# A decoder layer: three PSUM banks for the score units, output transposes in place, and a new order of a turn's first quarter

**Profile.** One profiled execution on the slowest core, in us unless ns is written; L12 is line 12 of the kernel. 1 busy time (PEld: TensorE's weight loads), 2 busy tenths in 40 slices (PEclk: granted clock), 3 DMA queues, 4 the chain that ended last, 5 costly groups with the idle time before them and its releaser, 6 DMA issues. The chain is left out here.

```text
span 188.9 us, 4477 instructions
## 1 busy us (share of the span) xinstructions
PE 162.6 (86%) x1429; PEld 87.2 (46%) x1429; DVE 133.5 (71%) x523; ACT 104.7 (55%) x211; POOL 90.6 (48%) x186
## 2 busy tenths in 40 slices
PE   7899799999999999999998976998873879999960
PEld 2375376434344444444453344667753324444540
DVE  1775599888797979797564469788377749798620
ACT  3155757484857666666658342566543325576650
POOL 6283046544435343444355424487840478734342
PEclk9999999999999999999999999999985599999995
DMA  4997683504040413000000389111110033310000
GB/s 126 266 252 236 145 196 117 153 5 125 10 122 24 106 36 95 2 2 5 0 2 5 76 382 421 65 55 33 57 56 31 26 85 82 100 36 14 31 21 12
DMA packets 10835, 17.06 MB, mean 90 GB/s; under 512 B 1858, under 2 KB 8900, under 8 KB 10556
## 3 DMA queue, kind: packets, MB, share of 16 engines
q1 hardware_dynamic: 9596, 14.81, 25.9%
q0 software_dynamic: 800, 1.84, 3.3%
q10 hardware_dynamic: 416, 0.13, 0.3%
HBM read 12.97 MB, written 3.80 MB: 89 GB/s over the span
## 5 line engine op out<-in xcount | busy, mean ns | idle before, releaser
L740 DVE CUSTOM_DVE_ANT_0 scored<-ps,late_keys 128x512 bf16<-128x512 f32 (+3 forms) x128 | 56.5, 488 | 11.0 <-PE ps L1054 9.9
L440 ACT ACTIVATE probs<-ps 128x1024 f32<-128x1024 f32 (+3 forms) x64 | 41.9, 697 | 22.8 <-PE ps L1054 22.5
L615 POOL TENSOR_SCALAR_AFFINE_SELECT probs<-probs 128x256 f32<-128x256 f32 x64 | 25.9, 408 | 38.3 <-ACT probs L440 37.6
L1054 PE MATMUL ps<-ks,qs 72*128 72x512 bf16 (+3 forms) x128 | 33.6, 304 | 3.8 <-DVE mx L740 2.8
L1054 PE MATMUL ps<-qs,ks 74*128 74x512 bf16 (+3 forms) x128 | 26.9, 299 | 0.1
L1054 PE MATMUL ps<-probs,vg 128*32 128x512 f32 (+3 forms) x256 | 23.9, 445 | 0.3 <-POOL probs L615 0.2
L1054 PEld LDWEIGHTS ps<-ks,qs 72*128 72x128 bf16 x128 | 10.1, 97 | 22.0 <-DVE mx L740 17.2
L650 POOL DMA_INDIRECT probs<-rows_dram,token_at x10 | 11.5, 1149 | 10.9 <-DVE token_at L994 8.2
L656 POOL DMA_INDIRECT out<-probs,token_at x10 | 10.4, 1039 | 12.3 <-DVE probs L1014 11.3
L1033 DVE COPY ks<-qs 128x704 f32 x30 | 14.5, 538 | 1.2 <-DVE unit_expert L997 0.8
L1054 PEld LDWEIGHTS ps<-qs,ks 74*128 74x128 bf16 x128 | 11.8, 98 | 7.1 <-ACT probs L440 1.1
(11 more groups left out here) (185 smaller groups left out, 320.1 us busy)
## 6 DMA issues: line engine op xcount, KB each, us to landing
qs<-in_gate_up SPq DMA_DIRECT2D x1, 2816.0 KB, 9.3
qs<-q_parts_dram SPq DMA_DIRECT2D x21, 96.0 KB
ks<-k_parts_dram SPq DMA_DIRECT2D x21, 96.0 KB
ks<-in_down SPq DMA_DIRECT2D x1, 1536.0 KB, 12.6
k_parts_dram<-part SPq DMA_DIRECT2D x4, 256.0 KB, 2.7
rows_dram<-row SPq DMA_DIRECT2D x8, 128.0 KB
q_parts_dram<-part SPq DMA_DIRECT2D x6, 128.0 KB, 2.6
x_sb<-in_x SPq DMA_DIRECT2D x2, 256.0 KB, 4.7
```

The source lines that it names most:

```text
L440: nc.scalar.activation(probs[:, kt, 2 * pair:2 * pair + 2, kt * P:T], ps[:, bk:bk + 2, kt * P:T], ACT.Exp, scale=float(DH) ** -0.5).then_i ...
L615: nc.gpsimd.affine_select(out=blk, in_=blk, compare_op=ALU.is_ge, fill=0.0, base=0, pattern=[[0, 2], [1, P]], channel_multiplier=-1)\
L740: read = v.tensor_tensor_reduce(out=scored[:, u % 2, keys], in0=bank(S_BANK[u % 2])[:, keys], in1=late_keys[:, T - w:T], scale=1.0, scalar ...
L1054: return nc.tensor.matmul(o, lhs, rhs, start=start, stop=stop)
```

**Starting point.**

- median of 3 runs: 190.06 us
- the profiled execution: own time / span of the profile: 190.58 us / 188.9 us
- busy: TensorE, VectorE, ScalarE, GpSimd: 162.6 us (86%), 133.5 (71%), 104.7 (55%), 90.6 (48%)
- the turns with score units (0 to 5): about 36.4 to 91.0 us of the span, 9.1 us each
- the last two turns (6 and 7): 91.0 to about 106 us
- maxima reductions (L740): 56.5 us busy, 11.0 us idle before them
- exponentials (L440): 41.9 us busy, 22.8 us idle before them
- weighted sums (L1054, out of probs and vg): 23.9 us busy

**Computes.**

```python
q, k, v = jnp.split(x @ W_attn + b_attn, 3, axis=-1)      # to heads: (B=2, H=16, T=512, dh=8)
w = jnp.einsum('bhqd,bhkd->bhqk', q, k) / jnp.sqrt(jnp.float32(dh))
bias = jnp.tril(jnp.ones((T, T), dtype=w.dtype))
w = softmax(w * bias - NEG_BIG * (1.0 - bias), axis=-1)
a = jnp.einsum('bhqk,bhkd->bhqd', w, v)
a = a.transpose(0, 2, 1, 3).reshape(B, T, D)
return a @ W_proj + b_proj
```

**Change tried.** The score units rotate over banks 0, 1 and 7 from group 1 on, and the maxima transposes take one place in that rotation. The output transposes write back into bank 6, where the weighted sums stood, so that the next weighted sum waits for VectorE's read of them (`attn_ready`) in place of ScalarE's copy. On TensorE the last weighted burst of group i-1 comes one score product earlier, the output transposes come earlier in the second quarter, the second score product of that quarter comes later, and the first weighted burst moves from the second quarter to the third, in front of the second burst. On ScalarE the output copy and the maxima copy stand between the two exponentials of the first quarter, and the two row DMAs in front of the second quarter's exponentials. On VectorE `attn_out` comes after 4 units of maxima, not 6.

```diff
-        scored = sb("scored", [P, 2, T], BF16)
+        scored = sb("scored", [P, 3, T], BF16)
...
-        S_BANK = (0, 1)
+        S_TURN = (0, 1, 7)
         ST_BANK = (2, 4)
         O_BANK = 6
-        MISC = 7
+        M_UNITS = [UNITS + 2] + [UNITS * (i + 2) + 2 for i in range(NG - 2)] + [UNITS * NG]
+        def s_bank(i, u):
+            if i == 0:
+                return u % 2
+            n = UNITS * i + u
+            return S_TURN[(n + sum(m <= n for m in M_UNITS)) % 3]
+        def m_bank(i):
+            return S_TURN[(M_UNITS[i] + i) % 3] if i + 1 < NG else S_TURN[2]
+        def unit_before(i, u):
+            if i == 0:
+                return u - 2
+            earlier = [m for m in range(UNITS * i + u) if s_bank(m // UNITS, m % UNITS) == s_bank(i, u)]
+            return earlier[-1] if earlier else -1
...
# ScalarE
             for i in range(NG):
-                exps(i, 0)
+                exps(i, 0, (0,))
                 if i >= 1:
                     o_copy(i - 1)
                 if i + 1 < NG:
                     m_copy(i + 1)
+                exps(i, 0, (1,))
+                if i + 1 < NG:
+                    max_rows(i + 1)
                 for kt in range(1, QT):
                     exps(i, kt)
-                    if kt == 1 and i + 1 < NG:
-                        max_rows(i + 1)
...
# VectorE
-                    maxima(i + 2, 0, 6)
+                    maxima(i + 2, 0, 4)
...
-                    maxima(i + 2, 6, UNITS)
+                    maxima(i + 2, 4, UNITS)
...
# TensorE, scores
-                    n = UNITS * i + u
-                    if n >= 2:
-                        pe.wait_ge(s["unit_read"], n - 1)
+                    before = unit_before(i, u)
+                    if before >= 0:
+                        pe.wait_ge(s["unit_read"], before + 1)
+                    copied = sum(m <= UNITS * i + u - 2 for m in M_UNITS)
+                    if copied:
+                        pe.wait_ge(s["m_t_ready"], copied)
...
# TensorE, max_transposes
-                if i >= 3:
-                    pe.wait_ge(s["attn_ready"], i - 2)
...
# TensorE, weighted
                 if kt == 0 and i >= 1:
-                    pe.wait_ge(s["o_copied"], i)
+                    pe.wait_ge(s["attn_ready"], i)
...
# TensorE, o_transposes
                 pe.wait_ge(s["o_copied"], i + 1)
-                pe.wait_ge(s["m_t_ready"], min(i + 3, NG))
-                if i >= 1:
-                    pe.wait_ge(s["attn_ready"], i)
                 for qt in range(QT):
-                    last = nc.tensor.transpose(bank(MISC)[:, qt * P:(qt + 1) * P], o_sb[:, qt * P:(qt + 1) * P], ident)
+                    last = nc.tensor.transpose(bank(O_BANK)[:, qt * P:(qt + 1) * P], o_sb[:, qt * P:(qt + 1) * P], ident)
...
# TensorE, a turn's quarter kt
                     scores_t(i, kt, 0)
                     if i + 2 < NG:
                         scores(i + 2, 3 * kt, 3 * kt + 1)
-                    scores_t(i, kt, 1)
+                    if kt == 0 and i >= 1:
+                        weighted(i - 1, QT - 1)
+                    if kt == 1 and i >= 1:
+                        o_transposes(i - 1)
+                    if kt != 1:
+                        scores_t(i, kt, 1)
                     if i + 2 < NG:
                         scores(i + 2, 3 * kt + 1, 3 * kt + 2)
-                    if kt >= 1:
-                        weighted(i, kt - 1)
-                    if kt == 0 and i >= 1:
-                        weighted(i - 1, QT - 1)
+                    if kt == 1:
+                        scores_t(i, kt, 1)
                     if kt == 0 and i + 1 < NG:
                         max_transposes(i + 1)
-                    if kt == 1 and i >= 1:
-                        o_transposes(i - 1)
+                    if kt == 2:
+                        weighted(i, 0)
+                    if kt >= 2:
+                        weighted(i, kt - 1)
                     if i + 2 < NG:
                         scores(i + 2, 3 * kt + 2, 3 * kt + 3)
```

More of the change, by code:

```diff
@@ L423, in m_copy @@
                     act.wait_ge(s["m_rows_even" if i % 2 else "m_rows_odd"], 16 * MP * ((i - 1) // 2 + 1))
-                copy(m_t[:, :], bank(MISC)[0:MP * GH, 0:T // 2].bitcast(BF16)).then_inc(s["m_t_ready"], 1)
+                copy(m_t[:, :], bank(m_bank(i))[0:MP * GH, 0:T // 2].bitcast(BF16)).then_inc(s["m_t_ready"], 1)
             def max_rows(i):
@@ L431, in max_rows, with exps @@
                                   m_t[GH * c:GH * (c + 1), :]).then_inc(s["m_rows_odd" if i % 2 else "m_rows_even"], 16)
-            def exps(i, kt):
-                for pair in range(2):
+            def exps(i, kt, pairs=(0, 1)):
+                for pair in pairs:
                     u = KU * i + 2 * kt + pair
@@ L739, in maxima @@
                         keys = slice(h * w, (h + 1) * w)
-                        read = v.tensor_tensor_reduce(out=scored[:, u % 2, keys], in0=bank(S_BANK[u % 2])[:, keys],
+                        read = v.tensor_tensor_reduce(out=scored[:, u % 3, keys], in0=bank(s_bank(i, u))[:, keys],
                                                       in1=late_keys[:, T - w:T], scale=1.0, scalar=LOWEST, op0=ALU.add,
@@ L757, in attn_out @@
                 dve.wait_ge(s["o_tr"], i + 1)
-                o = bank(MISC).rearrange("p (t h w) -> p t h w", t=QT, h=GH)
+                o = bank(O_BANK).rearrange("p (t h w) -> p t h w", t=QT, h=GH)
                 link(v.reciprocal(den[:], o[:, :, :, DH]))
@@ L1150, in scores @@
                     w = (qt + 1) * P
-                    n = UNITS * i + u
-                    if n >= 2:
-                        pe.wait_ge(s["unit_read"], n - 1)
+                    before = unit_before(i, u)
[4 more added lines that the diff above has]
+                        pe.wait_ge(s["m_t_ready"], copied)
                     for j in range(heads):
                         hh = GH * i + j0 + j
-                        o = bank(S_BANK[u % 2])[:, j * w:(j + 1) * w]
+                        o = bank(s_bank(i, u))[:, j * w:(j + 1) * w]
                         last = mm(o, qs[0:SC, hh, qt * P:(qt + 1) * P], ks[0:SC, hh, 0:w])
@@ L1161, in max_transposes @@
                 pe.wait_ge(s["mparts_ready"], i + 1)
-                if i >= 3:
-                    pe.wait_ge(s["attn_ready"], i - 2)
                 for qt in range(QT):
-                    last = nc.tensor.transpose(bank(MISC)[0:MP * GH, qt * P // 2:(qt + 1) * P // 2].bitcast(BF16),
+                    last = nc.tensor.transpose(bank(m_bank(i))[0:MP * GH, qt * P // 2:(qt + 1) * P // 2].bitcast(BF16),
                                                mparts[:, qt].rearrange("p c h -> p (c h)"), ident_bf)
```

**Effect.** Slower: a run takes 3.2% more time than it did.

The changed kernel takes 196.72 us (median of 4 runs, 196.54 to 196.76) against 190.24 us for the kernel before beside it: ratio 1.0318, 95% interval 1.0278 to 1.0358. It is 6.5 us slower. Executions of one kernel can differ by how long TensorE's clock stays down; the ratios leave out the slow ones, so a ratio need not be the quotient of the two medians beside it. The profiled execution took 196.72 us, with a span of 195.0 us.

A forecast was written before the change was run, and what follows sets the result against it. The prediction took TensorE to bound the loop, 8.68 us busy of a 9.10 us turn. Six turns at 0.3 us more gave 1.8, the last two turns 0.7: 190.1 + 1.8 + 0.7 = 192.6 us, range 188.8 to 195.0.

The forecast's parts named there:

- the last two turns cost 0.7 us more: Last two turns: no score units to win on, and the burst that filled TensorE's early gap stands late; 0.7 us more.
- the stages behind them only shift: Stages of the kernel behind the turns: they only shift in time, with no term in the sum.
- ScalarE's row DMAs hold the next exponential: First quarter of a turn: two row DMAs, 0.58 us each, delay ScalarE's next exponential to about 3.35 us.
- the last score product of the third quarter: Third quarter, TensorE: released at about 4.9 us from the turn's first exponential, against 4.82 before.
- the rest of the turn: From that score product to the next turn's first exponential: 4.29 us before, 0.75 of bank waits less, burst added: 4.5.
- the moved burst, put at 1.0 us: First weighted burst, now behind the third quarter's last score product: adds 1.0 us there.
- The ceiling of the change: Each turn on TensorE: the change adds no work, so at best about 0.4 us a turn could go.
- The counter-case: Row DMAs don't hold ScalarE, maxima transposes come in time: turn 8.8 us, kernel about 188.4; chance of faster 0.25.
- The rival reading of the longer turn: From the experiments, not the forecast: two weighted bursts in a row idle VectorE 1.4 us and set the turn; no chance given.

**Why the prediction was right in direction and wrong in size.**

The forecast was 192.6 us, 188.8 to 195.0; measured were 196.7, slower as forecast but beyond the range. The 6.5 us lost against the kernel before have two causes of about equal size, TensorE's clock (3.7 us) and the early issue of the row DMAs (3.8 us), less a gain of about 1 us. The forecast had the second and not the first. Point by point:

- The main cause of the miss is TensorE's clock, for which the forecast's sum had no term and gave no reason. The changed order makes TensorE wait more in turn 0 (busy 2.87 of 4 us where it was busy 3.54) and in turn 7 (busy 1.02 us of 2), and the granted clock then fell from 1.00 to 0.50 for 3 and 7 us. With ten dummy products put into those waits (and two semaphore waits that keep their banks safe), the clock stayed at 1.00, turn 0 fell from 10.73 to 9.50 us, turn 7 from 13.23 to 10.46, and the kernel from 196.7 to 193.05 us, 3.7 of the 6.5 us lost. The Trainium skill ("TensorE: Matmul & The Clock Gate", What's actually happening) says that the throttled state is the default and activity releases it; the run with the dummy products agrees, with a granted clock of 1.00 in both places. The same page of the Trainium skill (A second HAM failure mode: psum-queue depth-cycling) tells of short idle stretches between groups of matmuls that cost the clock; here, too, no single wait of the matmuls ahead of the falls was longer than 1.0 us.
- Which step of the new order takes the clock is only in part known. In turn 7 it fell in the profiles of all kernels with the first weighted burst in the third quarter and no dummies, and in none with the burst in the second. In turn 0 it fell also with the row DMAs alone put back, and with the burst alone put back, and didn't with ScalarE's whole old order. These are single profiles, and executions of one kernel differ: with ScalarE's old order they ran from 190.64 us (mean granted clock 0.963) to 197.01 (0.932).
- Both costs hang on the moved burst in most executions. With the first weighted burst alone put back into the second quarter, and everything else as changed, the kernel took 190.45 us (ratio to the kernel before 1.0016, 0.9985 to 1.0047) and a turn 9.10 us, though the row DMAs were still issued early.
- That the last two turns cost 0.7 us more is the other step that failed: they cost 4.1, of which 2.8 are the clock in turn 7. That the stages behind them only shift held (79.6 us against 80.1). At the full clock (with the dummy products) they cost 0.2 + 1.1 = 1.3 us, nearly twice the forecast; with the first weighted burst put back, turn 7 took 9.82 us and not 10.46, so 0.6 of it is that burst.
- That ScalarE's row DMAs hold the next exponential, and that the third quarter's score product waits for it, was right, and so was its size: a turn was forecast at 9.4 us and took 9.46. Its two parts were each off by 0.2 us and made up for each other: the last score product of the third quarter was forecast at 4.9 us behind the turn's start and went out at 5.1, and the rest of the turn was forecast at 4.5 and took 4.3, in part because the moved burst, put at 1.0 us, added 0.86 (0.85 us for the one burst there before, 1.71 for both). With these two DMAs alone put back behind the second quarter's exponentials a turn takes 8.93 us. With the dummy products as well the kernel takes 189.27 us against 190.3 before (ratio 0.9953, 0.9936 to 0.9971), and 3.8 us less than with the dummies alone. The Trainium skill ("DMA: Bandwidth & Descriptors", Issuing engines are not separate DMA queues) calls the sequencer's time to initiate a DMA usually small beside the DMA. Here the issue took 0.6 us each on ScalarE, and it counted because ScalarE was on the path just then; no row shows how long these transfers themselves took, so the comparison is not shown.
- The ceiling of the change, put at about 0.4 us a turn, was not reached: with both costs taken away a turn wins 0.18 us, less than half of it, and TensorE is busy 8.71 of 8.93 us.
- The counter-case, 188.4 us if the DMAs don't hold ScalarE and TensorE hardly waits, is 0.9 us below what the kernel gives once both costs are removed (189.27).
- Missed as well: the turns begin about 1 us earlier (35.68 against 36.66 us), as in every kernel with three banks (35.6 to 35.8). The likely reason is that the score units of group 1 use the third bank ahead of the turns, but no run isolates it, and with ScalarE's new order on the kernel before, with two banks, they began at 36.23. Without the falls of the clock the forecast would have been near, 192.6 against 193.05 us, and in part by luck: this gain of 1 us, which it lacked, makes up for what it put too low in turn 0 (0.5 us longer at the full clock) and in the last two.
- The rival reading of the longer turn, that two weighted bursts in a row starve VectorE, was tested and fell: VectorE's idle time was 1.4 us a turn and still 1.3 when the turn went from 9.46 to 8.93 us.

Without the two falls of the clock, and with the row DMAs at their old place, the change is worth about 1 us (189.27 against 190.31); the two costs are 3.7 and 3.8 us.

**What to carry to other kernels.**

Moving an operation earlier in one engine's program moves everything behind it later: before doing it, list what waits for those, and count the time in which a DMA is issued as work of the engine that issues it. A copy and a DMA issue belong where that engine waits anyway. Whenever an order makes TensorE wait in more places, look at the granted clock first and the waits second: here the clock fell behind waits of at most 1.0 us each, and ten dummy products, about 2 us of work in those waits (five of them took 1.24 us), gave 3.7 us back. And one profile is not enough where the clock falls in some executions only: look at the times and clocks of all of them.

**What the runs showed of the hardware.**

- The clock fell with no wait of the matmuls longer than 1.0 us. In the changed kernel TensorE was busy 0.78, 0.74, 0.84 and 0.51 us in the four microseconds from 36 to 40 ahead of one fall. But how busy it was does not tell by itself: with the row DMAs alone put back it was busy 0.78, 0.74, 0.84 and 0.97 us there, and the clock fell (0.69 from 40 to 41); with ScalarE's whole old order it was busy 0.80, 0.73, 1.00 and 0.83 us, nearly the same sum, and the clock stayed at 1.00, as it did in the kernel before (3.54 of the 4 us).
- The fall is not the same in every execution of a kernel: with the first weighted burst put back, eleven executions took 190.14 to 197.26 us, and in the longest the clock was down from about 39 to 56 us.
- On ScalarE work in flight went on while the two DMAs were issued, but nothing new started: the exponential ahead of the two issues (67.49 to 68.49) ran during them (67.61 to 68.80), and the next began 0.11 us after the second.
- A reordering can cost more alone than with its partner: ScalarE's new order took 7.2 us on the kernel before (197.47 against 190.31), 1.1 us a turn (10.21 against 9.11). In the whole change it costs 0.35 us a turn (9.46 against 9.11 with ScalarE's old order).
